# The last stage of a Hyena layer with an adapter: rounds of two tiles

## The chip, the cores and the metric

The kernel runs on one core of one Trainium2 chip. The metric is device microseconds (us) from start to end; lower is better. The engines are named as in the profile: PE is the TensorE matmul, PEld its weight load, DVE is VectorE, ACT is ScalarE, POOL is GpSimd, SP is SyncE, whose queue (SPq) issues most transfers.

## The reference

The input is x of 8 batches, 2048 positions and 512 channels. Two residual steps follow each other:

```python
x = x + hyena(_layernorm(x), ...)      # projection, short filter, long convolution, gate, out_w, out_b
x = x + adapters(_layernorm(x), ...)   # eight of 32 adapters, summed by their weights
```

Inside `hyena` only the last branch reaches the output:

```python
v_fft = jnp.fft.rfft(v, n=n, axis=1)
for i in range(ORDER):
    h_fft = jnp.fft.rfft(coefs[:, :, i], n=n, axis=0)
    conv = jnp.fft.irfft(v_fft * h_fft[None], n=n, axis=1)[:, :L, :]
    output = x_branches[i] * conv
return output @ out_w + out_b
```

## The kernel before

The program has four parts that run one behind the other: `prep` (filter network and weights), `front` (first normalization, projection, gate, first half of the transform), `middle` (products in the frequency domain) and `back`, the last stage, which the change touches. `back` goes over 8 batches of 16 tiles; a tile is 128 positions by 512 channels, in fp32.

For each tile `back` does, in this order, with the engine and the semaphore that announces the end:

- `load_conv`, `load_gate`, `load_x` (SP): three loads of 512, 256 and 2 x 128 KB. `load_edges` loads correction rows for two tiles at a time, in the first batch alone.
- `conv` (PE, `c_ps`): the last step of the inverse transform, two fp32 matmuls into one bank `psC`, each half of the partitions; the trace has each as two records, so 8 for two tiles.
- `correct` (POOL, `corr_done`): two operations that make the correction at the sequence's edge.
- `gate` (DVE, `a_done`, `o_done`): adds `psC` and the correction, multiplies by the gate.
- `turn_o` (PE, `p_ps`): four transposes into the one bank `psP`; `o_high` (ACT) and `o_low` (DVE, `o_lo`) split that bank into two fp32r halves `oh` and `ol`.
- `project` (PE, `o_ps`): the matrix `out_w`, 12 fp32r matmuls (`mm3` four times: L181, L182, L183) into `psO`.
- `residual` (DVE): adds x and the bias, then the two steps of the normalization's statistics. `scalars` and `bias_y` (POOL), `norm` (ACT, `z_done`). `bias_x` (DVE) has put the bias on x ahead of that.
- `turn_z` (PE): four transposes into the one bank `psT`; `z_high` (ACT) and `z_low` (DVE, `z_lo`) split it.
- `adapt` (PE, `ff_ps`): 12 fp32r matmuls with the adapters' sum, into `psF`.
- `finish` (DVE) and `store` (ACT's queue).

Each engine runs its own list of steps, written out by hand: `pipelined(engine, B, T, [(step, lag), ...])` calls every step of the list, in the list's order, once for each tile number s, for tile s - lag. Engines meet by semaphores alone. PE's list before is

```python
pipelined(pe, B, T, [(conv_pair, 0), (turn_w, 0), (turn_z_behind_conv, 4), (adapt, 5), (turn_z_behind_adapt, 4), (turn_o, 1), (project, 2)])
```

`conv_pair` acts at odd s for two tiles. In two steps PE thus does: two conv, `turn_z`, `adapt`, `turn_o`, `project`, `adapt`, `turn_z`, `turn_o`, `project`. A round means two such steps, from one conv pair to the next. `turn_w` acts in the first batch alone: 16 transposes that turn the adapters' sum.

DVE's list at each s is `gates` (lag 1), `residual` (3), `z_low` (4), `o_low` (1), `finish` (5), `bias_x` (0). POOL's is `correct` (0), `scalars` (3), `bias_y` (3). ACT's is `z_high` (4), `o_high` (1), `norm` (3), `store` (6). SP loads conv, edges, gate and x for each tile in turn; `load_conv` waits until PE has used the buffer two tiles back, `load_gate` until DVE has, `load_x` until `residual` four tiles back has run.

Of the kernel before, what the change touches and what calls it, by code (L numbers as in the profile page):

```python
# [159 lines left out]
def old(b, t, n):  # L160

    return not (isinstance(b, int) and b * T + t < n)


def hyena_adapter_kernel(nc, x, in_w, in_b, short_w, short_b, fw1, fb1, fw2, fb2, fw3, fb3,
# [973 lines left out]
    def back(bc, kept):  # L1139
        with ExitStack() as st:  # L1140
# [11 lines left out]
            o = sb("b_o", [P, 2, C])  # L1152
            oh = sb("b_oh", [P, 2, C], F32R)
            ol = sb("b_ol", [P, 2, C], F32R)
            y = sb("b_y", [P, 2, C])
# [6 lines left out]
            stats = sb("b_stats", [P, 6])  # L1162
            mv = sb("b_mv", [P, 2])
            rstd = sb("b_rstd", [P, 2])
# [4 lines left out]
            psC = [ps("b_psC0"), ps("b_psC1")]  # L1169
            psP = ps("b_psP")  # L1170
            psO = [ps("b_psO0"), ps("b_psO1")]
            psT = ps("b_psT")
            psF = [ps("b_psF0"), ps("b_psF1")]
# [28 lines left out]
            out_stored = [sem(f"b_out_stored{i}") for i in range(D)]  # L1202
            block = st.enter_context(nc.Block())

            def no(b, t):
# [17 lines left out]
            def _(sp):  # L1223
# [41 lines left out]

                pipelined(sp, B, T, [(load_conv, 0), (load_edges, 0), (load_gate, 0), (load_x, 0), (load_v0, 0)])

            @block.gpsimd
            def _(pool):
# [6 lines left out]
                def scalars(b, t):  # L1276

                    pool.wait_ge(mv_done, no(b, t) + 1)
                    if old(b, t, 2):
                        pool.wait_ge(z_done, no(b, t) - 1)  # L1280
                    r, m = rstd[:, t % 2:t % 2 + 1], shift[:, t % 2:t % 2 + 1]
                    pool.tensor_tensor(r, mv[:, 1:2], eps[:], ALU.add).then_inc(pow_step, 1)
                    pool.tensor_tensor(m, mv[:, 0:1], minus[:], ALU.mult).then_inc(pow_step, 1)
# [25 lines left out]

                pipelined(pool, B, T, [(correct, 0), (scalars, 3), (bias_y, 3)])  # L1310

            @block.scalar
            def _(act):
                def o_high(b, t):
                    act.wait_ge(p_ps, no(b, t) + 1)
                    if old(b, t, 2):
                        act.wait_ge(o_ps, no(b, t) - 1)
                    act.activation(oh[:, t % 2], psP[:], ACT.Copy).then_inc(o_hi, 1)

# [7 lines left out]
                def z_high(b, t):  # L1327
                    act.wait_ge(t_ps, no(b, t) + 1)
                    if old(b, t, 2):
                        act.wait_ge(ff_ps, no(b, t) - 1)  # L1330
                    act.activation(zh[:, t % 2], psT[:], ACT.Copy).then_inc(z_hi, 1)  # L1331

# [9 lines left out]

                pipelined(act, B, T, [(z_high, 4), (o_high, 1), (norm, 3), (w_high, 0), (store, 6)])
                for i in range(D):
# [3 lines left out]
            def _(pe):  # L1348
# [27 lines left out]
                def turn_o(b, t):  # L1376
                    pe.wait_ge(o_done, no(b, t) + 1)
                    if old(b, t, 1):
                        pe.wait_ge(o_lo, no(b, t))
                    for ct in range(CT):  # L1380
                        mm = pe.transpose(psP[:, ct * P:(ct + 1) * P], o[:, t % 2, ct * P:(ct + 1) * P], ident[:])  # L1381
                    mm.then_inc(p_ps, 1)

                def project(b, t):
                    pe.wait_ge(o_lo, no(b, t) + 1)
                    if old(b, t, 2):
                        pe.wait_ge(y_done, no(b, t) - 1)
                    for ct in range(CT):
                        mm = mm3(pe, psO[t % 2][:], oh[:, t % 2, ct * P:(ct + 1) * P], ol[:, t % 2, ct * P:(ct + 1) * P],
                                 woh[:, ct], wol[:, ct], ct == 0, ct == CT - 1)  # L1390
                    mm.then_inc(o_ps, 1)

                def turn_z(b, t):
                    pe.wait_ge(z_done, no(b, t) + 1)
                    if old(b, t, 1):
                        pe.wait_ge(z_lo, no(b, t))
                    for ct in range(CT):
                        mm = pe.transpose(psT[:, ct * P:(ct + 1) * P], z[:, t % 2, ct * P:(ct + 1) * P], ident[:])  # L1398
                    mm.then_inc(t_ps, 1)

                def turn_z_behind_conv(b, t):
                    if t % 2:
                        turn_z(b, t)

                def turn_z_behind_adapt(b, t):
                    if t % 2 == 0:
                        turn_z(b, t)

# [10 lines left out]

                pipelined(pe, B, T, [(conv_pair, 0), (turn_w, 0), (turn_z_behind_conv, 4), (adapt, 5), (turn_z_behind_adapt, 4), (turn_o, 1), (project, 2)])

            @block.vector
            def _(dve):
# [21 lines left out]

                def gates(b, t):

                    if not (isinstance(b, int) and b == 0 and t < 2 * EARLY):  # L1450
                        gate(b, t)
                    elif t % 2 == 0:
                        gate(b, t)
                        gate(b, t + 1)

                def o_low(b, t):
                    dve.wait_ge(o_hi, no(b, t) + 1)
                    dve.tensor_tensor(ol[:, t % 2], psP[:], oh[:, t % 2].bitcast(F32), ALU.subtract).then_inc(o_lo, 1)

                def residual(b, t):  # L1460
# [8 lines left out]
                    dve.wait_ge(bn_step, no(b, t) + 1)  # L1469
                    if old(b, t, 1):  # L1470

                        dve.wait_ge(norm_ready, no(b, t))
                    dve.sem_inc(passed, 1)
                    dve.bn_aggr(mv[:], stats[:]).then_inc(mv_done, 1)

                def z_low(b, t):
                    dve.wait_ge(z_hi, no(b, t) + 1)
                    dve.tensor_tensor(zl[:, t % 2], psT[:], zh[:, t % 2].bitcast(F32), ALU.subtract).then_inc(z_lo, 1)

# [96 lines left out]
```

## Time and profile before

| | us |
|---|---|
| median of 3 runs (2332.47 to 2340.05) | 2337.64 |
| the profiled execution | 2337.35 |
| its span, first to last instruction | 2335.5 |
| first conv of the last stage starts at | 1375.33 |
| last conv pair of the last stage starts at | 2299.92 |

The page lists busy time by engine over the whole span (PE 2295.1 us, DVE 1532.4, POOL 933.8, ACT 853.1) and the costliest groups of instructions. Matmul records overlap, since their ends are modelled: what a matmul costs is read from the distance between two starts, not from its length.

### The profile page before, as it was taken

What the parts mean: (1) busy time and instruction counts of PE and PEld (TensorE: products, weight loads), DVE (VectorE), ACT (ScalarE), POOL (GpSimd) and SP (SyncE); (2) the same over time, 40 slices, a digit from 0 to 9 for tenths busy, and PEclk for the clock granted to TensorE, in tenths of its full rate; (3) what the DMA queues carried; (4) which work ended last, traced back from release to release, by engine and by line L of the source; (5) the groups of instructions that cost most, each with busy time, mean ns of one, the idle gap of its engine ahead of it and who ended that gap; (6) DMA issues with size and microseconds to landing.
All of it is one profiled execution on the core that took longest, in us unless ns stands there. A gap on an engine that the chain in (4) does not pass through costs nothing.

```text
span 2335.5 us, 39721 instructions
## 1 busy us (share of the span) xinstructions
PE 2295.1 (98%) x12804; PEld 1593.7 (68%) x12804; DVE 1532.4 (66%) x2180; ACT 853.1 (37%) x1155; POOL 933.8 (40%) x1183
## 2 busy tenths in 40 slices
PE   8899999999999999899999979999999999999999
PEld 3577777777777777544444437777777777777777
DVE  7644434444444434377777757888888888888886
ACT  5444444444444444354444432222222222222222
POOL 2222222222222222100000027777777777777774
PEclk9899999999999999999999989999999999999999
DMA  9645454555455456589999988766666666666664
GB/s 301 200 165 183 145 167 144 180 165 192 137 184 160 150 182 242 212 322 366 370 361 361 365 308 258 214 180 179 179 179 179 179 178 179 177 174 178 180 179 105
DMA packets 179725, 493.98 MB, mean 212 GB/s; under 512 B 19139, under 2 KB 19460, under 8 KB 158796
## 3 DMA queue, kind: packets, MB, share of 16 engines
q1 hardware_dynamic: 149964, 392.47, 52.2%
q10 hardware_dynamic: 29696, 100.68, 12.2%
q8 instruction: 35, 0.57, 0.1%
q14 instruction: 30, 0.25, 0.0%
HBM read 274.93 MB, written 218.12 MB: 211 GB/s over the span
## 4 chain that ended last, share of the span: by engine, by line
PE 57%; DMA 1%; issue 0%; SPq 0%; DVE 0%; ACT 0%; DVEq 0%
PE m_psW L1046 9%; PE m_psA L1029 7%; PE b_psC L1367 5%; PE b_psF L183 5%; PE b_psF L181 5%; PE b_psO L181 5%; PE b_psO L183 5%; PE b_psF L182 5%; PE b_psO L182 5%; PE b_psT L1398 3%; PE b_psP L1381 2%; DMA b_fin<-wide_out 0%; DMA b_fin<-spec 0%; PE b_psF L1357 0%; SPq L1264 0%
## 5 line engine op out<-in xcount | busy, mean ns | idle before, releaser
L1135 DVE TENSOR_TENSOR m_m<-m_psA,m_spec 128x1024 f32<-128x1024 f32 x256 | 301.3, 1219 | 103.8 <-ACT m_spec L1081 63.1
L764 POOL TENSOR_TENSOR vl<-v,vh 128x512 fp32r<-128x512 f32 x128 | 165.2, 1291 | 390.1 <-ACT vh L722 390.1
L1046 PE MATMUL m_psW<-m_m,mats 64*64 64x512 f32 x2048 | 259.8, 592 | 1.7 <-issue 1.2
L1331 ACT ACTIVATE b_zh<-b_psT 128x512 fp32r<-128x512 f32 x128 | 76.5, 598 | 457.7 <-PE b_psT L1398 457.7
L865 DVE TENSOR_TENSOR gto<-psG,bgr 128x512 f32<-128x512 f32 x128 | 87.4, 683 | 195.4 <-PE psG L183 195.2
L181 PE MATMUL psV<-wvh,nth 128*128 128x512 f32 x512 | 213.6, 417 | 0.6 <-DVE ntl L846 0.6
L181 PE MATMUL b_psO<-woh,b_oh 128*128 128x512 f32 x512 | 211.4, 413 | 0.0
L1029 PE MATMUL m_psA<-m_xin,mats 64*64 64x512 f32 x1536 | 205.4, 599 | 5.9 <-PEq L555 3.0
L722 ACT ACTIVATE vh<-v 128x512 fp32r<-128x512 f32 x128 | 80.9, 632 | 341.3 <-DVE v L858 341.3
L181 PE MATMUL b_psF<-wfh,b_zh 128*128 128x512 f32 x512 | 205.4, 401 | 0.0
L182 PE MATMUL psV<-wvl,nth 128*128 128x512 f32 x512 | 201.0, 393 | 0.0
L183 PE MATMUL psV<-wvh,ntl 128*128 128x512 f32 x512 | 200.6, 392 | 0.0
L183 PE MATMUL b_psO<-woh,b_ol 128*128 128x512 f32 x512 | 200.3, 391 | 0.0
L183 PE MATMUL b_psF<-wfh,b_zl 128*128 128x512 f32 x512 | 200.2, 391 | 0.0
L182 PE MATMUL b_psO<-wol,b_oh 128*128 128x512 f32 x512 | 199.7, 390 | 0.0
L183 PE MATMUL psG<-wgh,ntl 128*128 128x512 f32 x512 | 199.5, 390 | 0.0
L182 PE MATMUL psG<-wgl,nth 128*128 128x512 f32 x512 | 199.2, 389 | 0.0
L181 PE MATMUL psG<-wgh,nth 128*128 128x512 f32 x512 | 199.2, 389 | 0.0
L182 PE MATMUL b_psF<-wfl,b_zh 128*128 128x512 f32 x512 | 199.1, 389 | 0.0
L846 DVE TENSOR_TENSOR ntl<-psT,nth 128x512 fp32r<-128x512 f32 x128 | 88.0, 687 | 168.7 <-ACT nth L716 168.7
L1091 ACT ACTIVATE wide_out<-m_psW 128x1024 f32<-128x1024 f32 x128 | 130.8, 1022 | 158.2 <-PE m_psW L1046 158.2
L1046 PEld LDWEIGHTS m_psW<-m_m,mats 64*64 64x64 f32 x2048 | 96.5, 134 | 128.7 <-issue 127.5
(138 smaller groups left out, 4659.7 us busy)
## 6 DMA issues: line engine op xcount, KB each, us to landing
spec<-wide_out SPq DMA_DIRECT2D x64, 1024.0 KB, 9.6
spec<-wide_out ACTq DMA_DIRECT2D x64, 1024.0 KB, 6.6
b_fin<-spec SPq DMA_DIRECT2D x126, 512.0 KB, 4.7
m_xin<-spec SPq DMA_DIRECT2D x30, 2048.0 KB, 10.1
xg<-in_L_attn_x_dram SPq DMA_DIRECT2D x64, 512.0 KB, 6.3
gate_d<-gto SPq DMA_DIRECT2D x32, 1024.0 KB, 3.9
b_gin<-gate_d SPq DMA_DIRECT2D x128, 256.0 KB, 3.8
b_xin<-in_L_attn_x_dram SPq DMA_DIRECT2D x256, 128.0 KB, 3.3
```

The source lines that it names most:

```text
L181: pe.matmul(out_ps, w_hi, d_hi, start=first, stop=False)
L182: pe.matmul(out_ps, w_hi, d_lo, start=False, stop=False)
L183: return pe.matmul(out_ps, w_lo, d_hi, start=False, stop=last)
L722: act.activation(vh[:, t % 2], v[:, t % 2], ACT.Copy).then_inc(v_hi, 1)
L764: pool.tensor_tensor(vl[:, t % 2], v[:, t % 2], vh[:, t % 2].bitcast(F32), ALU.subtract).then_inc(v_lo, 1)
L846: dve.tensor_tensor(ntl[:, t % 2], psT[t % 2][:].rearrange("p (k r) -> p k r", k=CT), nth[:, t % 2].bitcast(F32), ALU.subtract).then_inc(n ...
L865: dve.tensor_tensor(gto[:, slot, t % SUB], psG[:], bgr[:], ALU.add).then_inc(g_out, 1)
L1029: mm = pe.matmul(psA[k % RA][half[q], slot, :], w[half[slot]], xin[half[slot], par, B if k < 2 else 2 * (k - 2) + q, :], start=True, stop= ...
L1046: mm = pe.matmul(psW[pair % 2][half[slot], q, :], ws[slot][half[q]], m[half[q], pair % RM, part, slot, :], start=part == 0, stop=part == 1)
L1091: act.activation(wo[:, par, 2 * pair:2 * pair + 2, :], psW[pair % 2][:], ACT.Copy).then_inc(w_out, 1)
L1135: dve.tensor_tensor(m[:, (k - 2) % RM, part], psA[k % RA][:], spec[:, par, part], ALU.mult).then_inc(m_done, 1)
L1367: mm = pe.matmul(psC[t % 2][h * N1:(h + 1) * N1, :], s4[:, h * T + t, :], fin[:, t % 2, h, :], start=True, stop=True)
```

## The change

All of it is in `back`.

- PE's list becomes five kinds of work, each for two tiles in a row at odd s: two conv, two `adapt` (lag 6), two `turn_o` (lag 0: the tiles whose conv has just run), two `turn_z` (lag 4), two `project` (lag 2).
- `turn_o` writes into the tile's bank `psC`, which `gate` has read; `psP` is gone. The next `conv` into that bank waits for `o_low` in place of the gate's sum. `psT` has two banks in place of one, so `turn_z` waits for the `z_low` two tiles back.
- `oh` and `ol` have four buffers in place of two, `mv` two in place of one.
- SP, POOL, ACT and DVE have their lists in pairs too; SP's conv, gate and x loads are issued for two tiles at odd s, `load_edges` still at even s.

```diff
+            def pair(step):
+                def both_tiles(b, t):
+                    if t % 2:
+                        step(b, t - 1)
+                        step(b, t)
+                return both_tiles
...
-                pipelined(sp, B, T, [(load_conv, 0), (load_edges, 0), (load_gate, 0), (load_x, 0), (load_v0, 0)])
+                pipelined(sp, B, T, [(pair(load_conv), 0), (load_edges, 0), (pair(load_gate), 0), (pair(load_x), 0), (load_v0, 0)])
...
-                pipelined(pool, B, T, [(correct, 0), (scalars, 3), (bias_y, 3)])
+                pipelined(pool, B, T, [(odd(scalars), 6), (odd(bias_y), 6), (pair(correct), 0), (even(scalars), 5), (even(bias_y), 5)])
...
-                pipelined(act, B, T, [(z_high, 4), (o_high, 1), (norm, 3), (w_high, 0), (store, 6)])
+                pipelined(act, B, T, [(even(norm), 5), (odd(norm), 4), (pair(o_high), 0), (pair(z_high), 4), (w_high, 0), (pair(store), 6)])
...
                     if old(b, t, 2):
-                        pe.wait_ge(a_done, no(b, t) - 1)
+                        pe.wait_ge(o_lo, no(b, t) - 1)
...
                     pe.wait_ge(o_done, no(b, t) + 1)
-                    if old(b, t, 1):
-                        pe.wait_ge(o_lo, no(b, t))
                     for ct in range(CT):
-                        mm = pe.transpose(psP[:, ct * P:(ct + 1) * P], o[:, t % 2, ct * P:(ct + 1) * P], ident[:])
+                        mm = pe.transpose(psC[t % 2][:, ct * P:(ct + 1) * P], o[:, t % 2, ct * P:(ct + 1) * P], ident[:])
...
-                pipelined(pe, B, T, [(conv_pair, 0), (turn_w, 0), (turn_z_behind_conv, 4), (adapt, 5), (turn_z_behind_adapt, 4), (turn_o, 1), (project, 2)])
+                pipelined(pe, B, T, [(conv_pair, 0), (turn_w, 0), (pair(adapt), 6), (pair(turn_o), 0), (pair(turn_z), 4), (pair(project), 2)])
...
-                pipelined(dve, B, T, [(gates, 1), (residual, 3), (z_low, 4), (o_low, 1), (finish, 5), (bias_x, 0), (w_low, 0)])
+                pipelined(dve, B, T, [(odd(residual), 4), (pair(gate), 0), (pair(finish), 6), (pair(o_low), 0), (pair(z_low), 4), (pair(bias_x), 2), (w_low, 0), (even(residual), 3)])
```

`odd` and `even` are made like `pair` and run a step at odd or at even tiles alone.

## Rows read from the trace of the kernel before

**Rows 1.** Busy time by stage: us, each engine's busy time (count), PEclk, DMA share, GB/s.
```profile
1600.00:1800.00 200.00, 200.00 (x980) 150.13 (x981) 169.54 (x246) 52.87 (x82) 147.72 (x192) 1.00 0.63 179
```
**Rows 2.** Timeline of PE, one round: start, length, line, tiles, array tile, shape, count.
```profile
1711.12 1.94 PE L1367 MATMUL b_psC<-b_fin,b_s 128*64 128x512 f32 x8
1712.99 0.66 PE L1398 MATMUL b_psT<-b_ident,b_z 128*128 128x128 f32 x4
1713.40 0.47 PE L181 MATMUL b_psF<-wfh,b_zh 128*128 128x512 f32 x1
...
1716.23 0.60 PE L1381 MATMUL b_psP<-b_ident,b_o 128*128 128x128 f32 x4
1716.58 0.47 PE L181 MATMUL b_psO<-woh,b_oh 128*128 128x512 f32 x1
...
1719.41 0.39 PE L181 MATMUL b_psF<-wfh,b_zh 128*128 128x512 f32 x1
...
1722.14 0.60 PE L1398 MATMUL b_psT<-b_ident,b_z 128*128 128x128 f32 x4
1722.57 0.60 PE L1381 MATMUL b_psP<-b_ident,b_o 128*128 128x128 f32 x4
1722.93 0.48 PE L181 MATMUL b_psO<-woh,b_oh 128*128 128x512 f32 x1
...
1725.84 0.65 PE L1367 MATMUL b_psC<-b_fin,b_s 128*64 128x512 f32 x2
```
**Rows 3.** Timeline of PE in `prep`: fp32 on 128*64, then 128-wide fp32r matmuls.
```profile
24.40 1.02 PE L458 MATMUL pE<-w3e,ad_sum 128*64 128x512 f32 x4
25.35 0.50 PE L448 MATMUL pA<-b3hl,inside_r 64*128 64x512 f32 x1
25.69 0.39 PE L463 MATMUL pE<-b3ehl,ramp_r 64*128 64x512 f32 x1
```
**Rows 4.** Two DVE lines, 1500 to 2200 us: ns min/median/max, first and last start.
```profile
L1435 DVE TENSOR_TENSOR b_xin<-b_xin,bor x95: 679/1257/1842, 1504.4 to 2196.2; 128x512 f32<-128x512 f32 x95
L1446 DVE TENSOR_TENSOR b_o<-b_corr,b_gin x96: 691/1066/1774, 1499.3 to 2199.0; 128x512 f32<-128x512 f32 x96
```
**Rows 5.** Groups by line, 1425.9 to 2288 us: busy us, mean ns, idle before, releaser.
```profile
L1468 DVE BATCH_NORM_STATS2 b_stats<-b_y 128x6 f32<-128x512 f32 x117 | 81.3, 695 | 4.0
L1474 DVE BATCH_NORM_AGGREGATE b_mv<-b_stats 128x2 f32<-128x6 f32 x117 | 21.3, 182 | 21.5 <-DVE b_stats L1468 21.5
```
**Rows 6.** Timelines of PE and DVE: one `turn_o` and the `o_low` that follows it.
```profile
1701.51 0.60 PE L1381 MATMUL b_psP<-b_ident,b_o 128*128 128x128 f32 x4
...
1702.78 0.69 DVE L1458 TENSOR_TENSOR b_ol<-b_psP,b_oh 128x512 fp32r<-128x512 f32 x1 [0.60 <-ACT b_oh L1318]
```
**Rows 7.** Timelines of PE, SP and POOL at the start of the last stage.
```profile
1375.33 3.68 PE L1367 MATMUL b_psC<-b_fin,b_s 128*64 128x512 f32 x8 [7.04 <-DMA b_fin<-wide_out]
...
1378.19 1.78 SPq L1233 DMA_DIRECT2D b_edge_b<-edge_f  x2
...
1382.50 0.60 SPq L1249 DMA_DIRECT2D b_fin<-spec  x1
...
1386.14 1.26 POOL L1300 TENSOR_TENSOR b_corr<-b_edge_b,b_v_first 128x512 f32<-128x512 f32 x1 [15.80 <-DMA b_edge_b<-edge_f]
...
1390.01 1.97 PE L1367 MATMUL b_psC<-b_fin,b_s 128*64 128x512 f32 x4 [3.54 <-DMA b_fin<-spec]
...
1416.72 1.94 PE L1367 MATMUL b_psC<-b_fin,b_s 128*64 128x512 f32 x8
```
**Rows 8.** Busy time by stage (columns of rows 1), behind PE's longest wait there.
```profile
1390.00:1396.20 6.20, 6.19 (x20) 4.24 (x21) 4.62 (x8) 0.60 (x1) 2.85 (x5) 0.50 1.01 323
```
**Rows 9.** Timeline of PE at the end: the last conv pair, and the last wait.
```profile
2299.92 1.94 PE L1367 MATMUL b_psC<-b_fin,b_s 128*64 128x512 f32 x8
...
2325.29 0.63 PE L1398 MATMUL b_psT<-b_ident,b_z 128*128 128x128 f32 x4 [1.50 <-DVE b_zl L1478]
```

More of the change, by code:

```diff
@@ L1152, in back @@
             o = sb("b_o", [P, 2, C])
-            oh = sb("b_oh", [P, 2, C], F32R)
-            ol = sb("b_ol", [P, 2, C], F32R)
+            oh = sb("b_oh", [P, 4, C], F32R)
+            ol = sb("b_ol", [P, 4, C], F32R)
             y = sb("b_y", [P, 2, C])
@@ L1162, in back @@
             stats = sb("b_stats", [P, 6])
-            mv = sb("b_mv", [P, 2])
+            mv = sb("b_mv", [P, 2, 2])
             rstd = sb("b_rstd", [P, 2])
@@ L1169, in back @@
             psC = [ps("b_psC0"), ps("b_psC1")]
-            psP = ps("b_psP")
             psO = [ps("b_psO0"), ps("b_psO1")]
-            psT = ps("b_psT")
+            psT = [ps("b_psT0"), ps("b_psT1")]
             psF = [ps("b_psF0"), ps("b_psF1")]
@@ L1203, in back, with even, even_tile, odd @@
             block = st.enter_context(nc.Block())
+            def pair(step):
[4 more added lines that the diff above has]
+                return both_tiles
+            def even(step):
+                def even_tile(b, t):
+                    if t % 2 == 0:
+                        step(b, t)
+                return even_tile
+            def odd(step):
+                def odd_tile(b, t):
+                    if t % 2:
+                        step(b, t)
+                return odd_tile
             def no(b, t):
@@ L1281, in scalars @@
                     r, m = rstd[:, t % 2:t % 2 + 1], shift[:, t % 2:t % 2 + 1]
-                    pool.tensor_tensor(r, mv[:, 1:2], eps[:], ALU.add).then_inc(pow_step, 1)
-                    pool.tensor_tensor(m, mv[:, 0:1], minus[:], ALU.mult).then_inc(pow_step, 1)
+                    pool.tensor_tensor(r, mv[:, t % 2, 1:2], eps[:], ALU.add).then_inc(pow_step, 1)
+                    pool.tensor_tensor(m, mv[:, t % 2, 0:1], minus[:], ALU.mult).then_inc(pow_step, 1)
                     pool.wait_ge(pow_step, 3 * no(b, t) + 2)
@@ L1315, in o_high @@
                     act.wait_ge(p_ps, no(b, t) + 1)
-                    if old(b, t, 2):
-                        act.wait_ge(o_ps, no(b, t) - 1)
-                    act.activation(oh[:, t % 2], psP[:], ACT.Copy).then_inc(o_hi, 1)
+                    if old(b, t, 4):
+                        act.wait_ge(o_ps, no(b, t) - 3)
+                    act.activation(oh[:, t % 4], psC[t % 2][:], ACT.Copy).then_inc(o_hi, 1)
                 def norm(b, t):
@@ L1330, in z_high @@
                         act.wait_ge(ff_ps, no(b, t) - 1)
-                    act.activation(zh[:, t % 2], psT[:], ACT.Copy).then_inc(z_hi, 1)
+                    act.activation(zh[:, t % 2], psT[t % 2][:], ACT.Copy).then_inc(z_hi, 1)
                 def store(b, t):
@@ L1388, in project @@
                     for ct in range(CT):
-                        mm = mm3(pe, psO[t % 2][:], oh[:, t % 2, ct * P:(ct + 1) * P], ol[:, t % 2, ct * P:(ct + 1) * P],
+                        mm = mm3(pe, psO[t % 2][:], oh[:, t % 4, ct * P:(ct + 1) * P], ol[:, t % 4, ct * P:(ct + 1) * P],
                                  woh[:, ct], wol[:, ct], ct == 0, ct == CT - 1)
@@ L1394, in turn_z @@
                     pe.wait_ge(z_done, no(b, t) + 1)
-                    if old(b, t, 1):
-                        pe.wait_ge(z_lo, no(b, t))
+                    if old(b, t, 2):
+                        pe.wait_ge(z_lo, no(b, t) - 1)
                     for ct in range(CT):
-                        mm = pe.transpose(psT[:, ct * P:(ct + 1) * P], z[:, t % 2, ct * P:(ct + 1) * P], ident[:])
+                        mm = pe.transpose(psT[t % 2][:, ct * P:(ct + 1) * P], z[:, t % 2, ct * P:(ct + 1) * P], ident[:])
                     mm.then_inc(t_ps, 1)
[L1403 to L1409, printed above, removed]
                 def adapt(b, t):
@@ L1446, in gate @@
                     dve.tensor_tensor(o[:, t % 2], corr[:, t % 2], gin[:, t % 2], ALU.mult).then_inc(o_done, 1)
[L1448 to L1454, printed above, removed]
                 def o_low(b, t):
                     dve.wait_ge(o_hi, no(b, t) + 1)
-                    dve.tensor_tensor(ol[:, t % 2], psP[:], oh[:, t % 2].bitcast(F32), ALU.subtract).then_inc(o_lo, 1)
+                    dve.tensor_tensor(ol[:, t % 4], psC[t % 2][:], oh[:, t % 4].bitcast(F32), ALU.subtract).then_inc(o_lo, 1)
                 def residual(b, t):
@@ L1469, in residual @@
                     dve.wait_ge(bn_step, no(b, t) + 1)
-                    if old(b, t, 1):
-                        dve.wait_ge(norm_ready, no(b, t))
+                    if old(b, t, 2):
+                        dve.wait_ge(norm_ready, no(b, t) - 1)
                     dve.sem_inc(passed, 1)
-                    dve.bn_aggr(mv[:], stats[:]).then_inc(mv_done, 1)
+                    dve.bn_aggr(mv[:, t % 2], stats[:]).then_inc(mv_done, 1)
                 def z_low(b, t):
                     dve.wait_ge(z_hi, no(b, t) + 1)
-                    dve.tensor_tensor(zl[:, t % 2], psT[:], zh[:, t % 2].bitcast(F32), ALU.subtract).then_inc(z_lo, 1)
+                    dve.tensor_tensor(zl[:, t % 2], psT[t % 2][:], zh[:, t % 2].bitcast(F32), ALU.subtract).then_inc(z_lo, 1)
                 def finish(b, t):
```

## The prediction

> **What bounds the kernel now.** I read the busy time by stage first. In the last stage, which alone is changed, PE is busy for all of the 200 us that the row shows, at a granted clock of 1.00; DVE is busy for 85% of them and POOL for 74% [rows 1]. A busy PE says little, as its records overlap, so the second view is PE's timeline, read by starts. One round of two tiles runs from 1711.12 to 1725.84, so 14.72 us, and each run of one kind of work ends where the next starts: there is no wait in it [rows 2]. From 1416.72 [rows 7] to the last conv pair at 2299.92 [rows 9] lie 60 rounds, 883.2 us or 14.72 each: the one round stands for all. So there the change can only win what PE loses between two kinds of work, and can lose if some other chain needs more than 14.72 us a round. Start and end of the stage, where PE does wait, are counted apart.
>
> **What the switches cost.** From the starts of rows 2: conv pair 1.87, transposes 0.41, 12 matmuls 2.83, transposes 0.35, 12 matmuls 2.83, 12 matmuls 2.73, transposes 0.43 and 0.36, 12 matmuls up to the conv pair 2.91; together 14.72 [rows 2]. The 12 of `adapt` that follow `project` without a switch take 2.73, 0.2275 each. The same 12 behind transposes take 0.10 more, but the transposes ahead of them then take 0.08 less (0.35 against 0.43 where more transposes follow). So going from transposes to matmuls costs 0.02 net, and going to conv costs 0.08 (2.91 against 2.83).
>
> **The round after.** Conv pair, 24 `adapt`, 16 transposes, 24 `project`. Priced by the same rows: 1.87 + (2.73 + 2.73) + (4 x 0.43 - 0.08 = 1.64) + (2.83 + 2.73 + 0.08 = 5.64) = 14.61, plus a price e for entering matmuls straight from conv. That order is nowhere in the stage before. Lower end: e = 0, and no reason lets it be negative, as 0.2275 is the undisturbed distance. The transposes that follow conv today pay 0.06 (0.41 against 0.35). The nearest row is in `prep`: fp32 work on a 128*64 array tile, as conv is, followed by fp32r matmuls on a 128-wide tile. The last matmul's start is handed over after the same time as at conv's end (four records in 0.95), and the first fp32r matmul then takes 0.34 instead of 0.23 [rows 3]: 0.11; with the slower matmuls that follow an entry today (0.02) I get e = 0.13 as the upper end and take e = 0.12. The round becomes 14.73, between 14.61 and 14.74; over 60 rounds +0.6 us, between -6.6 and +1.2. In short, the switches that go are the cheap ones (transposes and matmuls share one array tile, 128*128), and both costly ones, into and out of 128*64, stay [rows 2].
>
> The Trainium skill, page "TensorEngine Tiling (Array Packing)", section Key Properties, says that changing the tiling mode, not merely the tile, drains the engine. This speaks against the change: by it the number of drains in a round stays two, and the sum would be 14.72, no gain at all. No row here shows conv directly ahead of `adapt`, so it is not yet tested.
>
> **What the other engines must hold.** Two new chains reach across the round. Conv to gates to `turn_o`: the two `adapt` (5.5 us) lie in between, and the gates need, behind two conv, 2 x (0.69 + 1.07) = 3.5 [rows 4, 5]. The second is DVE's own order: from the start of `turn_o` to the last gate of the next round it runs `o_low` twice, `z_low` twice, `bias_x` twice, `residual` twice, `gate` twice, and must be through before the next `turn_o`, one round later. `turn_o` to `o_low` takes 1.27 [rows 6]; DVE's instructions with one operand in PSUM and the statistics take 0.69 or so and the aggregation 0.18 plus a wait of 0.18 [rows 5]; with b for `bias_x` and g for the gate's product the chain is 1.27 + 4 x 0.69 + 2b + 2 x (0.69 + 0.69 + 0.36) + 2 x (0.69 + g) = 8.9 + 2(b + g). With the medians 1.26 and 1.07 [rows 4] that is 13.6, so 1.1 us to spare. `finish` falls into the gap while DVE waits for `adapt` and `turn_o`. POOL idles a quarter of the time [rows 1]; its `correct` can run as soon as the last round's gates are done, and what follows `scalars` is asked for only behind the next `adapt`. The new wait of conv for `o_low` sits behind the two `project` (5.6 us), which cover it; without that cover conv would start about 1.0 us late (1.27 + 2 x 0.69 less the 1.64 of transposes). SP's pairs of conv loads are issued when conv has run and have nearly a round to land; behind `load_x`, which now waits for a `residual` early in the round, they lose about 1 us of it. All this I cost at nothing.
>
> **Start of the stage.** Before: first conv at 1375.33, the pair of tiles 6 and 7 at 1416.72 [rows 7]. After, at tiles 6 and 7 PE has done less (no `adapt`, one `project` and one `turn_z` fewer), and makes it up at the end. In the queue, the edge load (1378.19) goes ahead of the conv load of tile 2, and that of tile 3 no longer stands behind gate and x loads: it goes out when conv 1 is through, near 1379.1, instead of 1382.50, so its conv, 7.5 us behind the issue, comes near 1386.6 instead of 1390.01 [rows 7]. POOL starts `correct` at 1386.14 now, 7.95 behind the edge issue [rows 7]; up to 1.3 us sooner after, or more if the edges land sooner for being first. Gate 3 waits for four POOL operations, so `turn_o` of tile 3 ends between 1389 and 1393; I take 1391. From there: two `project` 5.56, the second pair of conv 1.87, then `residual` 1 and two gates, which nothing covers yet, as no `adapt` runs: 5.4 from the end of `project`, the 1.87 included; transposes 0.87; two `project` 5.56. The pair of tiles 6 and 7 starts at 1391 + 5.56 + 5.4 + 0.87 + 5.56 = 1408.4, between 1406.4 and 1410.4. The granted clock was 0.50 (1.2 GHz) for 6.2 us after PE's wait of 3.54 [rows 7, 8]; after, the waits there are shorter and more of them, and I leave up to 2 us on the high side for it.
>
> **End of the stage.** Before: 2335.5 - 2299.92 = 35.6 from the last conv pair [rows 9]. After, from there: a round of 14.73; 24 `adapt`, 8 transposes, 24 `project` = 5.46 + 0.79 + 5.56 = 11.8; 24 `adapt` and 8 transposes 6.3; then the same kind of wait as today's 1.50 (copy, subtraction, semaphores) [rows 9], 1.2 as the second four transposes run in it; 24 `adapt` 5.56; and from the last matmul to the end 4.3 as now. Sum 43.9.
>
> **Sum.** 1408.4 + 60 x 14.73 (883.8) + 43.9 = 2336.1, against a span of 2335.5: +0.6 us. Around the span lie 1.85 us (2337.35 - 2335.5), and the median of the runs is 0.3 above the profiled execution. I forecast 2338.3 us, bounds -8.6 to +4.6 around it (switch price -7.2 to +0.6, start -2 to +4): 2330 to 2343.
>
> **Rivals.**
> First, slower: DVE sets the round. `bias_x` and the gate's product read both operands from SBUF and spread from 0.68 to 1.84 and from 0.69 to 1.77, while other DVE work stands at 0.69; I take it that they lengthen when POOL's large operations run beside them. Pairing may lay them over `correct` more often. The chain is 8.9 + 2(b + g), so it exceeds 14.73 when b + g passes 2.9; today's medians sum to 2.3, the maxima to 3.6 [rows 4]. At the maxima a round takes 16.1 and the kernel 2338 + 60 x 1.4 = 2422; halfway between break-even and maxima 15.4 and 2378; just past it, at b + g = 3.1, 15.1 and 2360, the most likely of these. Against it: `correct` of a round is done, by POOL's order, before DVE comes to `bias_x`, and the gates run beside `bias_y` rather than `correct`. The Trainium skill, page "SBUF — State Buffer", section Who interferes with whom, says that a VectorE instruction with two SBUF inputs and a GpSimd one that reads SBUF exclude each other for a whole instruction; the spread of rows 4 fits that. Chance 0.11.
> Second, faster: the switches cost more than I can see in one round's starts, e is 0 and the start falls at its early end: 2338.3 - 8.6, or 2329 to 2331. Chance 0.14.
> Third, the start is worse: the gates uncovered in three rounds, and PE at half clock through two `project`, +9: 2347. Chance 0.08.
> Fourth, the pairs change nothing at all, 14.72 a round: that lies inside the forecast.
>
> **How the numbers follow.** Forecast 0.67, within 2330 to 2343. A measurement of this kernel tells 0.3%, 7 us, from no change: 2330.6 to 2344.7. The range reaches from 2329, the faster rival, to 2352, past the third: the first (0.11) is left out above, and some hundredths below. Faster: 0.12, most of the second rival; slower: 0.20, the first, the third and a little of the forecast's tail; same 0.68.
>
> **What would show it.** In PE's timeline of the changed kernel: conv pairs 14.6 to 14.75 apart with no wait; first to second matmul of `adapt` behind conv 0.34; 16 transposes in 1.64. If conv pairs stand over 14.9 apart with `turn_o` waiting for DVE's product, the first rival holds. If tiles 6 and 7 start after 1413, the start is worse than worked out. The prediction is wrong if the distance of matmuls inside the long runs is not 0.2275.

## The result, and the profile after

| | before | after |
|---|---|---|
| median of the runs | 2333.96 us (2330.02 to 2340.35) | 2339.12 us (2336.02 to 2346.32) |
| ratio to before | 1 | 1.0026 [1.0018, 1.0034] |
| profiled execution: time, span | 2337.35 us, 2335.5 us | 2336.02 us, 2334.2 us |
| the stage, first conv to end (mean of three profiled executions each) | 960.7 us | 965.8 us |

The change makes the kernel slower by 0.26%, 5.2 us. A single profiled execution doesn't show this: the one of after is even 1.3 us shorter than the one of before, because the parts ahead of the stage, which the change doesn't touch, let its first conv start at 1370.54 us in it and at 1375.33 us in before [rows 7]. So each kernel was profiled three times, and the stage alone is compared, from the start of its first conv. It is cut at two more places, the start of the conv pair of tiles 6 and 7 and that of the last pair:

| us | first conv to tiles 6, 7 | 60 rounds | of one round | last pair to end | stage |
|---|---|---|---|---|---|
| before, three executions | 41.4, 42.3, 41.8 | 883.2, 883.3, 883.2 | 14.720 | 35.6 | 960.2, 961.2, 960.7 |
| after, three executions | 33.0, 37.4, 35.1 | 886.8 each | 14.780 | 43.9 | 963.7, 968.1, 965.7 |
| difference of the means | -6.7 | +3.6 | +0.060 | +8.2 | +5.1 |

The stage's 5.1 us agree with the 5.2 us of the medians; that they agree to 0.1 is partly chance, as the start of after alone differs by up to 4.4 between its three executions. Start and end nearly cancel (work that PE hasn't done by tiles 6 and 7 it does at the end), with 1.5 us left; the rounds add 3.6.

The busy time of after by stage, with the columns of [rows 1] and over the same stretch:

```profile
1600.00:1800.00 200.00, 200.00 (x980) 151.27 (x979) 151.59 (x243) 50.24 (x83) 142.12 (x187) 1.00 0.60 179
```

PE is busy for all of it, as before; DVE went from 169.54 to 151.59 us [rows 1]. The next fence is PE's timeline of after through one round, in the columns of [rows 2]:

```profile
1699.13 1.94 PE L1386 MATMUL b_psC<-b_fin,b_s 128*64 128x512 f32 x8
1701.00 0.50 PE L181 MATMUL b_psF<-wfh,b_zh 128*128 128x512 f32 x1
1701.34 0.40 PE L182 MATMUL b_psF<-wfl,b_zh 128*128 128x512 f32 x1
1701.58 0.40 PE L183 MATMUL b_psF<-wfh,b_zl 128*128 128x512 f32 x1
...
1706.62 1.03 PE L1398 MATMUL b_psC<-b_ident,b_o 128*128 128x128 f32 x8
1707.49 1.04 PE L1415 MATMUL b_psT<-b_ident,b_z 128*128 128x128 f32 x8
1708.28 0.48 PE L181 MATMUL b_psO<-woh,b_oh 128*128 128x512 f32 x1
1708.60 0.40 PE L182 MATMUL b_psO<-wol,b_oh 128*128 128x512 f32 x1
...
1713.91 1.94 PE L1386 MATMUL b_psC<-b_fin,b_s 128*64 128x512 f32 x8
```

Read by starts: conv pair 1.87, 24 `adapt` 5.62, 16 transposes 0.87 + 0.79, 24 `project` 5.63, together 14.78. No line carries a wait. So the round is longer although no engine holds PE up; the time lies between PE's own instructions. At 0.2275 apart the 24 `adapt` would take 5.46: they lose 0.16. Of that 0.11 is the first step (1701.00 to 1701.34), and the rest comes after it. The distances between starts that follow, as means over 1500 to 2200 us, are 240, 235, 233, 236, 224, 231, 236, 228, 232 and 231 ns, then 227.

DVE's two lines of [rows 4], in after (ns min/median/max, first and last start):

```profile
L1442 DVE TENSOR_TENSOR b_xin<-b_xin,bor x96: 681/684/689, 1503.4 to 2198.7; 128x512 f32<-128x512 f32 x96
L1453 DVE TENSOR_TENSOR b_o<-b_corr,b_gin x94: 691/908/1231, 1509.5 to 2191.0; 128x512 f32<-128x512 f32 x94
```

`bias_x` fell from a median of 1257 ns to 684 and spreads no more; the gate's product fell from 1066 to 908 and its maximum from 1774 to 1231 [rows 4]. This is DVE's timeline of after in the round shown above:

```profile
1702.52 0.68 DVE L1448 TENSOR_TENSOR b_corr<-b_psC,b_corr 128x512 f32<-128x512 f32 x1
1703.24 1.22 DVE L1453 TENSOR_TENSOR b_o<-b_corr,b_gin 128x512 f32<-128x512 f32 x1
...
1706.82 0.69 DVE L1483 TENSOR_TENSOR ad_sum<-b_psF,b_yb 128x512 f32<-128x512 f32 x1 [1.76 <-PE b_psF L183]
```

The second gate ends at 1704.46, and the transposes that read it start at 1706.62: 2.2 us to spare, and DVE then waits for PE.

### The profile page after: what moved, and what is told of

It reads as the page before. It is cut to its first block, busy times and chain, and to the rows that moved or that the text cites. A ratio compares the mean times of both kernels' runs of the same rounds, so it can differ in the third digit from the quotient of the medians.

```text
span 2334.2 us, 39644 instructions
## 1 busy us (share of the span) xinstructions
PE 2291.4 (98%) x12804; PEld 1596.6 (68%) x12804; DVE 1471.7 (63%) x2180; ACT 842.9 (36%) x1155; POOL 917.5 (39%) x1183
## 4 chain that ended last, share of the span: by engine, by line
PE 57%; DMA 1%; DVE 0%; POOL 0%; ACT 0%; issue 0%; SPq 0%; DVEq 0%; POOLq 0%
PE m_psW L1046 9%; PE m_psA L1029 7%; PE b_psF L181 6%; PE b_psF L182 5%; PE b_psO L182 5%; PE b_psO L181 5%; PE b_psF L183 5%; PE b_psO L183 5%; PE b_psC L1386 5%; PE b_psT L1415 2%; PE b_psC L1398 2%; DMA b_fin<-wide_out 0%; DMA b_edge_b<-edge_f 0%; POOL b_corr L1321 0%; POOL b_corr L1319 0%
## 5 line engine op out<-in xcount | busy, mean ns | idle before, releaser
L1343 ACT ACTIVATE b_z<-b_y,b_shift,b_rstd 128x512 f32<-128x512 f32 x128 | 104.4, 815 | 484.4 <-POOL b_shift L1306 484.4
L181 PE MATMUL b_psO<-woh,b_oh 128*128 128x512 f32 x512 | 205.4, 401 | 0.0
```

The lines of the kernel that those rows point to most:

```text
L181: pe.matmul(out_ps, w_hi, d_hi, start=first, stop=False)
L1343: act.activation(z[:, t % 2], y[:, t % 2], ACT.Identity, bias=shift[:, t % 2:t % 2 + 1], scale=rstd[:, t % 2:t % 2 + 1]).then_inc(z_done, 1)
```

## The experiments

The theory: PE sets the round, and its length is the sum of the runs of work plus what each entry into another kind costs. The dear entry is the one from conv (array tile 128*64) straight into the fp32r matmuls of `adapt`; before had transposes in between. The rivals: another engine's chain lengthens the round, or the pairing of loads or the start makes the difference.

**The dear entry alone, in the kernel before.** `adapt` goes right behind conv and both `turn_z` behind it; nothing else changes.

```diff
-pipelined(pe, B, T, [(conv_pair, 0), (turn_w, 0), (turn_z_behind_conv, 4), (adapt, 5), (turn_z_behind_adapt, 4), (turn_o, 1), (project, 2)])
+pipelined(pe, B, T, [(conv_pair, 0), (turn_w, 0), (adapt, 5), (turn_z, 4), (turn_o, 1), (project, 2)])
```

> The kernel before with one line of PE's list changed: turn_z always behind adapt, so conv is followed by matmuls and one run of transposes fewer stands in a round. Theory (entering matmuls from conv costs more than entering transposes: 0.16 in the changed kernel's round against 0.06 and a cheap 0.02): by the rows of before 14.64 + 0.16 = 14.80 us a round, first to second matmul behind conv 0.34, total +5 us, about +0.2%. Rival (fewer runs of one kind are cheaper, and the changed kernel's 14.78 comes from something else, such as the shared banks or the long runs of 24): 14.64 to 14.70 a round, total -1 to -5 us.

Measured: 2342.0 us, ratio 1.0033 [1.0023, 1.0043], round 14.833. PE's timeline of this kernel, first the 12 `adapt` behind `project`, then the 12 behind conv:

```profile
1704.51 0.39 PE L181 MATMUL b_psF<-wfh,b_zh 128*128 128x512 f32 x1
...
1707.24 0.60 PE L1398 MATMUL b_psT<-b_ident,b_z 128*128 128x128 f32 x4
...
1710.97 1.94 PE L1367 MATMUL b_psC<-b_fin,b_s 128*64 128x512 f32 x8
1712.84 0.50 PE L181 MATMUL b_psF<-wfh,b_zh 128*128 128x512 f32 x1
1713.18 0.40 PE L182 MATMUL b_psF<-wfl,b_zh 128*128 128x512 f32 x1
```

The former take 2.73, the latter run from 1712.84 to 1715.73, 2.89; means over the stage are 2.726 and 2.900. The same 12 instructions with the same operands cost 0.17 more, and only what PE did ahead of them differs. Behind transposes they take 2.83 [rows 2], so conv makes them 0.07 dearer than transposes do; but transposes get 0.08 shorter when matmuls follow, and conv takes 1.87 whatever follows. The round grows by 0.11, since the transposes behind conv, which this edit removes, cost 0.06. The expected 14.80 was 0.03 too low, the rival's 14.64 to 14.70 is out: this kernel has no shared banks, no pairs and no runs of 24. The end was 37.45 and the start 43.0, 1.8 and 1.2 over before, so the total is 8.0 us over before instead of the expected 5; why these two are longer stays open.

**Transposes put back behind conv, in the kernel after.** Both `turn_z` right behind conv, `adapt` and `finish` one round later.

```diff
-pipelined(pe, B, T, [(conv_pair, 0), (turn_w, 0), (pair(adapt), 6), (pair(turn_o), 0), (pair(turn_z), 4), (pair(project), 2)])
+pipelined(pe, B, T, [(conv_pair, 0), (turn_w, 0), (pair(turn_z), 6), (pair(adapt), 8), (pair(turn_o), 0), (pair(project), 2)])
...
-pipelined(dve, B, T, [(odd(residual), 4), (pair(gate), 0), (pair(finish), 6), (pair(o_low), 0), (pair(z_low), 4), (pair(bias_x), 2), (w_low, 0), (even(residual), 3)])
+pipelined(dve, B, T, [(odd(residual), 4), (pair(gate), 0), (pair(z_low), 6), (pair(finish), 8), (pair(o_low), 0), (pair(bias_x), 2), (w_low, 0), (even(residual), 3)])
```

> The changed kernel with turn_z moved directly behind conv (lag 6), adapt two steps later (lag 8), and the steps of ACT and DVE to match. All stays in pairs. Theory (it is the way from conv to matmuls that costs): a round is conv 1.87, 8 transposes 0.84, 24 matmuls 5.56, 8 transposes 0.79, 24 matmuls 5.64, so 14.70 us, 0.08 under the changed kernel and even with before, though it has one switch more; start and end of the stage cost about 4 us more, as adapt comes a round later, so the total stays within 2 us of the changed kernel's. Rival (pairs, the shared banks, or 24 matmuls in a row make the round longer): 14.78 or more.

Measured: 2437.72 us, ratio 1.0441 [1.0424, 1.0458], round 16.29. A miss. The groups of waits of this kernel, 1500 to 2200 us (engine, line, awaited: us in total, times, longest):

```profile
ACT b_zh L1350 <- PE b_psF L183: 363.5, 86, 8.5
POOL b_yb L1327 <- DVE ad_sum L1483: 223.2, 43, 8.9
...
PE b_psC L1398 <- DVE b_o L1453: 31.0, 45, 3.7
```

POOL's `bias_y` writes one of four `yb` buffers, and with `finish` a round later the buffer that it wants is still read: up to 8.9 us of waiting on POOL. `correct` stands behind it in POOL's list, so the gates come late, and PE waits for them. I had moved a consumer without counting its buffers. Where PE ran undisturbed, the pieces agree with the theory (conv 1.868, 8 transposes 0.848, 24 `adapt` behind them 5.555 to 5.564 instead of 5.62), but the total says nothing of the entry.

**The same question without the later `finish`.** In the kernel after, one of the two `turn_z` goes behind conv, the other stays behind `turn_o`; ACT and DVE follow.

```diff
-pipelined(pe, B, T, [(conv_pair, 0), (turn_w, 0), (pair(adapt), 6), (pair(turn_o), 0), (pair(turn_z), 4), (pair(project), 2)])
+pipelined(pe, B, T, [(conv_pair, 0), (turn_w, 0), (even(turn_z), 5), (pair(adapt), 6), (pair(turn_o), 0), (odd(turn_z), 4), (pair(project), 2)])
```

> The changed kernel with the even tile's turn_z between conv and adapt (its z is normalized by then), its z_high and z_low moved to match; all else in pairs as in the change. Theory (the price is that of matmuls straight behind conv): a round is conv 1.87, transposes 0.41, 24 matmuls 5.56, 12 transposes 1.23, 24 matmuls 5.63, so 14.70 us instead of 14.78, although it has one switch more; start and end of the stage as in the changed kernel (33.0 and 43.9 us); total 5 us under the changed kernel, level with before. Rival (pairs as such or the shared banks cost): 14.78 or more. If z is late, PE waits in front of these transposes and the round passes 14.78.

Measured: 2341.81 us, ratio 1.0035 [1.0023, 1.0047]. PE's timeline of this kernel, one steady round, and a line of its first batch:

```profile
1423.81 0.66 PE L1415 MATMUL b_psT<-b_ident,b_z 128*128 128x128 f32 x4 [1.14 <-ACT b_z L1343]
...
1704.50 1.94 PE L1386 MATMUL b_psC<-b_fin,b_s 128*64 128x512 f32 x8
1706.37 0.65 PE L1415 MATMUL b_psT<-b_ident,b_z 128*128 128x128 f32 x4
...
1712.33 1.03 PE L1398 MATMUL b_psC<-b_ident,b_o 128*128 128x128 f32 x8
1713.20 0.60 PE L1415 MATMUL b_psT<-b_ident,b_z 128*128 128x128 f32 x4
...
1719.20 1.94 PE L1386 MATMUL b_psC<-b_fin,b_s 128*64 128x512 f32 x8
```

The steady round is 14.70 exactly: it has one switch more than after and is 0.08 shorter. Nearly all of that is in two pieces: the 24 `adapt` take 5.55 instead of 5.62, and the 16 transposes 1.64 instead of 1.66 (means, 1500 to 2200 us). With the first experiment this settles the round: `adapt` straight behind conv lengthens it in the kernel before, and transposes between the two shorten it in the kernel after. The kernel doesn't gain by it: five rounds of the first batch take 15.5 to 16.0, where PE waits for `norm` on ACT ahead of the early `turn_z` (1.14 us in the line above, 0.78 a round later), and the end takes 45.7. From tiles 6 and 7 to the last pair are 887.7 us, 0.9 more than in after. The step was right, the total a miss, for a wait that I had not counted.

**The loads alone.** The kernel before with the change's order on SP.

```diff
-pipelined(sp, B, T, [(load_conv, 0), (load_edges, 0), (load_gate, 0), (load_x, 0), (load_v0, 0)])
+pipelined(sp, B, T, [(pair(load_conv), 0), (load_edges, 0), (pair(load_gate), 0), (pair(load_x), 0), (load_v0, 0)])
```

> The kernel before with SP's list alone in pairs, as in the change (edges first, then two conv loads, two gate loads, two x loads). Theory: the start is held by the order of the loads, so conv of tile 3 starts about 3 us sooner and the first conv to that of tiles 6 and 7 takes 38 to 39 us instead of 41.4; the round stays 14.72; total -2 to -3 us, -0.1%. Rival: the start is held by gates and projection behind one another, and a sooner conv only waits: 41.4 us, no change. On the bad side, paired loads could come late in the steady rounds: PE then waits for b_fin and the round passes 14.72.

Measured: 2334.48 us, ratio 1.0005 [0.9993, 1.0017]; round 14.720, start 41.0, stage 959.8. No difference: the start is 0.8 shorter than the mean of before, where 2.4 to 3.4 were expected, and the rival held. So the paired loads cost nothing here, and the shorter start of after doesn't come from SP's order alone. It comes with the new lists of the other engines, PE's above all, which has done less by tiles 6 and 7; none of these was tried alone.

**Fewer entries into conv.** If the way into and out of 128*64 is what costs, doing it half as often must help. In the kernel before, conv for four tiles in a row, with four banks for it that `turn_o` reuses, one bank for `project`'s sums, and the steps behind it two tiles later.

```diff
-            psC = [ps("b_psC0"), ps("b_psC1")]
-            psP = ps("b_psP")
-            psO = [ps("b_psO0"), ps("b_psO1")]
+            psC = [ps(f"b_psC{i}") for i in range(4)]
+            psO = ps("b_psO")
...
+                    elif t % 4 == 3:
+                        for k in range(t - 3, t + 1):
+                            conv(b, k)
...
-pipelined(pe, B, T, [(conv_pair, 0), (turn_w, 0), (turn_z_behind_conv, 4), (adapt, 5), (turn_z_behind_adapt, 4), (turn_o, 1), (project, 2)])
+pipelined(pe, B, T, [(conv_pair, 0), (turn_w, 0), (turn_z_behind_conv, 6), (adapt, 7), (turn_z_behind_adapt, 6), (turn_o, 3), (project, 4)])
```

> The kernel before with conv for four tiles in a row instead of two: four psC banks, turn_o into them as in the change, one psO bank, two more buffers for the conv loads, lags two higher. Transposes and matmuls alternate as before. Theory (the ways into and out of conv's 128*64 array tile are what costs, about 0.14 into it and 0.14 out of it): half of these go, so 29.44 - 0.28 = 29.16 us for four tiles, 14.58 for two, -8 us over the stage; the start loses some of that, as four conv stand ahead of the first gate: total -2 to -8 us. Rival: with three steps in a row without conv DVE, which needs some 6.3 us a step, becomes the bound, or the single psO bank makes project wait for residual: 14.8 or more.

Measured: 2336.22 us, ratio 1.0016 [1.0003, 1.003], stage 965.3. PE's timeline of this kernel, an undisturbed round of four tiles:

```profile
1399.18 1.94 PE L1371 MATMUL b_psC<-b_fin,b_s 128*64 128x512 f32 x8
...
1428.42 1.94 PE L1371 MATMUL b_psC<-b_fin,b_s 128*64 128x512 f32 x8
```

An undisturbed round takes 29.24 (1399.18 to 1428.42) against 2 x 14.72 = 29.44: one way in and out less is worth 0.20 (expected 0.28). But only five of the rounds are so, and one takes 29.29; most take 29.46 to 29.66, where the four transposes of `turn_o` ahead of `project` take up to 0.59 instead of 0.35, a stretch for which the profile names no wait. And 50.4 us lie behind the last conv, as more work is left there. The price of the way in and out had the expected direction, but the kernel is 2.1 us slower: it lost more in those rounds and at the end than it gained.

**The same with DVE's order changed**, so that the sum of `residual` comes ahead of the gate.

```diff
-pipelined(dve, B, T, [(gate, 3), (residual, 5), (z_low, 6), (o_low, 3), (finish, 7), (bias_x, 4), (w_low, 0)])
+pipelined(dve, B, T, [(residual, 5), (gate, 3), (statistics, 5), (z_low, 6), (o_low, 3), (finish, 7), (bias_x, 4), (w_low, 0)])
```

> The run with conv by four, and one thing more: DVE's residual is split, so that the sum that frees the one psO bank runs at the head of DVE's step, ahead of the gate, and the statistics behind it. In that run's trace most four-tile rounds took 29.46 to 29.66 us and six took 29.24; the runs of transposes ahead of project are 0.06 to 0.23 us longer in the long ones. Theory (project waits there for residual to free psO): 29.24 in nearly all, so -7 us against the run with conv by four, some 2329 us, -0.2% against before. Rival (the wait is for the gate or for o_low behind a full DVE): 29.5 stays, or grows, as the gate now stands behind the sum.

Measured: 2366.7 us, ratio 1.0145 [1.0127, 1.0163], rounds of 30.2. A miss; the rival, that PE would then wait for the gate, held. The gate's product by lines (busy us, mean ns, idle before and its releaser, 1500 to 2200 us), first in the kernel before this one, conv by four:

```profile
L1452 DVE TENSOR_TENSOR b_o<-b_corr,b_gin 128x512 f32<-128x512 f32 x95 | 83.9, 884 | 12.0 <-DVE b_corr L1447 9.8
```

and with the sum first:

```profile
L1452 DVE TENSOR_TENSOR b_o<-b_corr,b_gin 128x512 f32<-128x512 f32 x93 | 121.1, 1303 | 11.9 <-DVE b_corr L1447 10.2
```

The groups of waits with the sum first:

```profile
PEld b_psC L1387 <- DVE b_o L1452: 27.4, 46, 0.9
...
PE b_psC L1387 <- DVE b_o L1452: 13.5, 23, 0.7
```

The same product, only later in DVE's order, takes 1303 ns instead of 884 there. Here the first rival of the prediction, a gate too late for `turn_o`, is real; in the rounds of after it is not. What lengthened the transposes in the run before this one stays open.

**The kernels themselves again**, for the start, which differs from one execution to the next. The changed kernel, unaltered, two more times, and the kernel before, two more times:

> The changed kernel once more, for a second trace. The first trace puts 963.7 us on the last stage against 960.2 and 961.2 of before, 3 us, while the medians of the runs differ by 5. Theory: the stage's start varies by one or two us with the landing of its first loads, all else stands: 14.78 a round, 43.9 us at the end. Rival: the parts ahead of the stage have become longer too: first conv later than 1370 to 1376.

> The changed kernel a third time, for the spread of the stage's start (33.0 and 37.4 us from the first conv to that of tiles 6 and 7 in two traces). Theory: between 33 and 38 again, rounds 14.78, end 43.9.

> The kernel before once more, for a second trace. Theory: the parts ahead of the last stage vary from run to run by some us (first conv at 1370 to 1376), the last stage does not: 960.2 us from its first conv to the end, 14.72 a round, within 0.5 us. Rival: the last stage varies too.

> The kernel before a third time, for the same: 41.4 and 42.3 us in two traces. Theory: 41 to 43 again, rounds 14.72, end 35.6.

Measured: the starts and stages in the table above; the changed kernel timed again gave 2340.67 us, ratio 1.0031 [1.002, 1.0042]. Rounds and ends are the same in all executions of a kernel (one round of before, 14.82, apart), so only the start varies: by 0.9 in before, by 4.4 in after. PE's timeline at the start of after, the profiled execution:

```profile
1370.54 3.68 PE L1386 MATMUL b_psC<-b_fin,b_s 128*64 128x512 f32 x8 [8.05 <-DMA b_fin<-wide_out]
1378.45 1.08 PE L1386 MATMUL b_psC<-b_fin,b_s 128*64 128x512 f32 x4 [1.82 <-DMA b_fin<-spec]
...
1391.85 1.94 PE L1386 MATMUL b_psC<-b_fin,b_s 128*64 128x512 f32 x8
1395.26 0.66 PE L1398 MATMUL b_psC<-b_ident,b_o 128*128 128x128 f32 x4 [1.48 <-DVE b_o L1453]
1396.58 0.66 PE L1398 MATMUL b_psC<-b_ident,b_o 128*128 128x128 f32 x4 [0.67 <-DVE b_o L1453]
1403.53 1.94 PE L1386 MATMUL b_psC<-b_fin,b_s 128*64 128x512 f32 x8
```

and of the second execution, with the longest start:

```profile
1368.33 4.04 PE L1386 MATMUL b_psC<-b_fin,b_s 128*64 128x512 f32 x8 [5.38 <-DMA b_fin<-wide_out]
1378.43 1.08 PE L1386 MATMUL b_psC<-b_fin,b_s 128*64 128x512 f32 x4 [3.82 <-DMA b_fin<-spec]
...
1391.59 1.94 PE L1386 MATMUL b_psC<-b_fin,b_s 128*64 128x512 f32 x8
1396.43 1.07 PE L1398 MATMUL b_psC<-b_ident,b_o 128*128 128x128 f32 x4 [2.91 <-DVE b_o L1453]
...
1405.73 1.94 PE L1386 MATMUL b_psC<-b_fin,b_s 128*64 128x512 f32 x8
```

SP's timeline, in the first:

```profile
1371.20 0.90 SPq L1252 DMA_DIRECT2D b_edge_b<-edge_f  x2
1372.59 2.25 SPq L1268 DMA_DIRECT2D b_fin<-spec  x2
```

and in the second:

```profile
1370.93 2.11 SPq L1252 DMA_DIRECT2D b_edge_b<-edge_f  x2
1373.13 1.29 SPq L1268 DMA_DIRECT2D b_fin<-spec  x2
```

The edge load, first in the queue after the change, and the conv loads behind it go out at nearly the same time, but the first conv was 2.2 us earlier in the second execution: seen from it, the edge load is 2.60 us late there and 0.66 in the first. Conv of tile 2 then waits 3.82 instead of 1.82, and the conv pair of tiles 4 and 5 starts 23.3 instead of 21.3 us behind the first conv. From there to tiles 6 and 7 it is 14.1 against 11.7, where PE waits 2.91 and 0.26 for the two gates instead of 1.48 and 0.67 and the granted clock is lower behind it: its mean is 0.72, with 0.50 (1.2 GHz) from 1397 to 1399 and 1.00 (2.4 GHz) later; the busy time by stage (columns of [rows 1]) of the second execution:

```profile
1396.00:1402.00 6.00, 5.31 (x24) 4.59 (x25) 4.55 (x8) 2.98 (x5) 4.69 (x7) 0.72 1.02 343
```

The third execution doesn't follow this order. Timelines of its PE, SP, POOL and DVE:

```profile
1369.21 3.68 PE L1386 MATMUL b_psC<-b_fin,b_s 128*64 128x512 f32 x8 [7.28 <-DMA b_fin<-wide_out]
...
1370.50 0.90 SPq L1252 DMA_DIRECT2D b_edge_b<-edge_f  x2
...
1389.54 1.94 PE L1386 MATMUL b_psC<-b_fin,b_s 128*64 128x512 f32 x8
...
1392.70 1.27 POOL L1327 TENSOR_TENSOR b_yb<-b_y,adb_sum 128x512 f32<-128x512 f32 x1
...
1393.00 1.52 DVE L1453 TENSOR_TENSOR b_o<-b_corr,b_gin 128x512 f32<-128x512 f32 x1
...
1394.57 0.66 PE L1398 MATMUL b_psC<-b_ident,b_o 128*128 128x128 f32 x4 [3.09 <-DVE b_o L1453]
...
1404.27 1.94 PE L1386 MATMUL b_psC<-b_fin,b_s 128*64 128x512 f32 x8
```

Its edge load is 1.29 us late, between the other two, but its way to tiles 4 and 5 is the shortest, 20.3, and the way from there to tiles 6 and 7 the longest, 14.7. What lengthens the latter is the gate of tile 4, and the clock behind it. Its product started 0.30 us behind POOL's `bias_y` and took 1.52 in the third execution, as in the second; in the first it started 0.98 behind it, when `bias_y` was nearly through, and took 0.84. PE waited for it 3.09 and 2.91 against 1.48, and from 1397 to 1399 the granted clock was 0.52 and 0.50 against 1.00. So the start is worth -4 to -9 us. The late edge load fits only the second execution's longer way to tiles 4 and 5. What brings `bias_y` beside the gate in two executions of three stays open, as no start was changed alone.

No version here is faster than the kernel before.

## Why the prediction was right and wrong

**What bounds it.** Right: PE is busy throughout the rounds, without a wait, in both kernels.

**The time, and the difference.** 2338.3 was forecast and 2339.12 measured, so the case (within 0.3%) and the range hold. That the two times lie so close is luck, as two errors offset each other: the forecast started from 2337.64, the median of the runs shown, and over more runs before has 2333.96, 3.7 lower; and the change costs 5.2 instead of 0.7, 4.5 more. (The lower bound was added up wrong: -7.2 and -2 make -9.2, not -8.6. Nothing hangs on it here.) As a forecast of the difference it is 4.5 us short, by these terms:

- **The round, the step that failed: the price e and the 16 transposes.** 14.73 was forecast, at most 14.74; 14.78 was measured, just outside the 14.6 to 14.75 that were named as the sign. Conv's 1.87 is exact. The 24 `project` take 5.63 (5.64), the 16 transposes 1.66 (1.64), and the 24 `adapt` 5.62 instead of 5.46 + 0.12, so e is 0.16 to 0.17 and the upper bound of 0.13 was too low. The first step is what [rows 3] gave, 0.34; what I took for the slower matmuls behind it, 0.02, was the net cost of an entry from transposes, and the ten distances that follow here come to 0.05 or so. The bound was closed by a row that could show no more than a first distance: two fp32r matmuls, the first on a 64*128 tile and the second on 128*128 [rows 3], so that another change of tile lies inside its 0.34; that 0.34 came true here is partly luck. This is 60 x 0.05 = 3.0 us.
- **The start, its mean inside the bounds.** 33.1 from the first conv was forecast (31 to 37); 33.0, 37.4 and 35.1 were measured, the second a little above the bound, mean 35.2: +2.1 us. The path was right in detail in the first execution: the conv pair of tiles 4 and 5 after 21.3 us (21.2 worked out), 11.7 to tiles 6 and 7 (11.8). In the other two the way from tiles 4 and 5 on took 2.5 and 3.0 more. The upper side of 4 us was for POOL's four operations ahead of gate 3 and for the clock; the clock's part came, but that POOL's `bias_y` lengthens the gate of tile 4 I had thought of for the rounds alone. And the edge load at the head of SP's queue I had counted only as sooner, while in the second execution, where it was late, the way to tiles 4 and 5 took 2.0 more.
- **Before's own stage.** 960.2 in the execution of the forecast, 960.7 as a mean, nearly all of it in the start: -0.5.
- **The end, exact.** 43.9 forecast, 43.9 in all three executions. Its path too: the last `adapt` 34.0 us behind the last conv pair worked out, 33.95 measured (2324.28 - 2290.33), though the last wait is 0.98 instead of 1.2.

3.0 + 2.1 - 0.5 = 4.6, near the 4.5 that were missing; the start's mean of three is not known to 0.1.

**"The switches that go are the cheap ones" was right, and should have been carried further.** Before has transposes between conv and `adapt` in every round. In the runs an entry from conv costs 0.06 if transposes follow (0.41 against 0.35, [rows 2]) and 0.17 if `adapt` does, and from the transposes to matmuls it is 0.02 net. So the change replaces a switch of 0.06 and two of 0.02 by one of 0.17, which makes 0.07 against the 0.06 measured; conv straight into `adapt` without the change's other parts gives a round of 14.83, and after with four transposes put back 14.70.

**The first rival (DVE)** is out for the rounds of this kernel; at the start of the stage its mechanism shows, in the gate of tile 4. What I took from the spread of [rows 4] was the right mechanism, but the pairing worked the other way: the gate's product and `bias_x` got shorter, b + g is 0.68 + 0.91 = 1.59 by the medians against 2.9, and 2.2 us are to spare. The argument in the text against the rival (`correct` is done before DVE comes to `bias_x`) agrees with it: in the round shown above POOL's last `correct` ends at 1709.58 and `bias_x` starts at 1710.29. The Trainium skill, "SBUF — State Buffer", Who interferes with whom, has a VectorE instruction with two SBUF inputs and a GpSimd instruction that reads SBUF exclude each other. The trace agrees: 681 to 689 ns for `bias_x` with POOL idle beside it, and 1.52 us for the product beside `bias_y`.

**The second rival (faster)** had e = 0; e is 0.17. **The third (start +9)** did not come: the longest of the starts is 4.3 over the forecast. **The fourth (nothing changes)** is out too: 14.72 and 14.78 repeat to 0.01 in all executions but for the one round named above. The rule of the Trainium skill's "TensorEngine Tiling (Array Packing)", Key Properties, says that a change of the tiling mode drains the engine. By it the round was to be 14.72, no gain. There was no gain, but the round is 14.78, as the price at the change of array tile depends on what comes next, 0.06 or 0.17. That the tile is what costs, and not the type of the operands, which changes too, no run tried alone; the change of type without one of tile, from the transposes to the matmuls, costs 0.02 net.

## What to carry to other kernels

When PE is never idle, cost a new order of its work by the starts of the pieces in the trace, and price every pair of neighbours that it creates, over ten or more matmuls, not by the first distance: here one new neighbourhood of 0.17 us cost more than all the switches that were saved. Where two array tiles must alternate, try transposes between the small one and a long run of fp32r matmuls, or enter the small one less often: either made the undisturbed round shorter here. Then count buffers and waits of whatever moved with it, which ate the gain each time. And compare a stage from its own first instruction, over several executions: the parts ahead of it vary by more than the change is worth.

## What the hardware showed that I had not expected

- **An entry from 128*64 into fp32r matmuls costs more than its first step**: 341 ns, then ten distances of 224 to 240, against 227 undisturbed; 0.17 us in all, and the same in two kernels. Behind transposes it is 314 and then at once 232, 231, 227 for `project` in after. `adapt` behind transposes (in before, and in after with one `turn_z` behind conv) has 313 and then 224, 231, 236, 228, 232 or 233, and 231: the last six of the ten distances are the same there. So what conv adds to an entry is 28 ns in the first distance and four more slow ones, 34 ns in all.
- **DVE with two SBUF operands** runs at 684 ns with no spread where POOL's large operations don't lie beside it, against 679 to 1842 [rows 4]. DVE lost a tenth of its busy time by this alone. It is worth nothing here, as PE bounds the stage.
- **The clock at the start** fell behind PE's shorter waits too: to 0.50 (1.2 GHz) behind the 2.91 shown above. Behind a wait of 1.87 in the profiled execution of after the mean is 0.66 in the row here (columns of [rows 1]), part of it at 1.2 and part at 2.4 GHz; behind the 1.48 and 0.67 later in that execution it stayed at 1.00:

```profile
1384.20:1389.20 5.00, 5.00 (x17) 4.07 (x18) 4.22 (x6) 1.57 (x3) 2.55 (x2) 0.66 1.03 379
```
